# Four graph-attention layers on eight cores: the first weight loaded in halves, VectorE's small steps folded away, a new order

### What is the reference?

```python
def _layernorm(x, axis=-1, eps=1e-05):
    m = jnp.mean(x, axis=axis, keepdims=True)
    v = jnp.var(x, axis=axis, keepdims=True)
    return (x - m) / jnp.sqrt(v + eps)
...
    h = jnp.maximum(_layernorm(x, axis=-1), 0.0)
    x = x + _L0_gnn_ref(adj, h, ...)   # 4 heads: softmax(leaky(src + dst)) @ (h @ W1), + b1, elu; again with W2, one head
    h = jnp.maximum(_layernorm(x, axis=-1), 0.0)
    x = x + _L1_gnn_ref(h, adj, ...)   # v = h @ W.T + b; softmax(v A v.T, masked) @ v, elu
    h = jnp.maximum(_layernorm(x, axis=-1), 0.0)
    x = x + _L2_gnn_ref(h, adj, ...)   # softmax(leaky(src + dst)), the 16 largest of a row kept, @ (h @ W), elu
    h = jnp.maximum(_layernorm(x, axis=-1), 0.0)
    x = x + _L3_gnn_ref(h, adj, ...)   # softmax(leaky(src + dst)) @ (h @ w), elu
    return x
```

### What does the change do?

The first weight comes as two loads, half 1 ahead of everything else, and the adjacency comes as two loads. A third block of zero count and constant sum in the statistics yields variance plus epsilon out of the aggregation, so the separate addition goes. The first layer norm no longer divides by the deviation in GpSimd: VectorE takes the part above the mean, and the deviation is multiplied in with the bias. The dots use another VectorE instruction. The divisions by the row's sum in C and E move from VectorE to GpSimd. Layer 3 (D) no longer carries an added one in its values: its scores come out of the same ScalarE copy, and its ELU and residual are two VectorE steps as in layer 4 (E), instead of one of VectorE and one of GpSimd. All banks and the order of steps on all engines are new; of the latter only the beginning of TensorE's is shown. The six warm-up products stay six.

```diff
-    "warm": (0,), "bb1": (1,), "w1T0": (3,), "cf0": (6,), "w1T1": (2,), "cf1": (5,), "t1": (1,), "c": (3,),
...
+    "warm": (0,), "bb1": (1,), "w1T1": (0,), "cf1": (1,), "w1T0": (0,), "tr0": (2, 3, 0, 3, 0, 5, 0, 1), "t1": (4,),
...
-        w1_in = sb("w1_in", [P, KC * 2, HALF_HID])
+        w1_in = sb("w1_in", [P, 2, KC, HALF_HID])
-        stats = each("stats", [G, 6])
+        stats = each("stats", [G, 9])
         mv = each("mv", [G, 2])
-        nmean = each("nmean", [G])
...
-            return made, lambda part: w1_s[:, part, :, HALF_HID:HALF].rearrange("p (c t) n -> p t c n", t=2)[:, half, :, :]
+            return made, lambda part: w1_s[:, part, :, HALF_HID:HALF][:, half * KC:(half + 1) * KC, :]
...
+            def load_adj(half):
+                pairs = slice(half * G, (half + 1) * G)
+                graphs = slice(half * G * G, (half + 1) * G * G)
+                sp.dma_start(adj_s[:, pairs, :, :].rearrange("p q g n -> p (q g) n"), adj[:, graphs, :]).then_inc(sem(f"adj_in{half}"), 16)
...
+            load(w1_in[:, 1, :, :], w1[1], "w1_in1")
             load_x(0)
-            load(w1_in[:, :, :], w1, "w1_in")
+            load(w1_in[:, 0, :, :], w1[0], "w1_in0")
             load(wl_in[:, :, :], wl, "wl_in")
             load(alt_in[:, :, :], alt, "wl_in")
             load_x(1)
-            load(adj_s[:, :, :, :].rearrange("p q g n -> p (q g) n"), adj, "adj_in")
+            load_adj(0)
             load_x(2)
             load_x(3)
+            load_adj(1)
             load(w2_in[:, :, 0:DIM], w2, "w2_in")
...
-                pool.wait_ge(*done(f"nv{k}", u))
-                nc.gpsimd.tensor_tensor(rstd[:, p, g:g + 1], vare[:, p, g:g + 1], minus_half[:, :], ALU.pow)\
+                pool.wait_ge(*done(f"aggr{k}", u))
+                nc.gpsimd.tensor_tensor(rstd[:, p, g:g + 1], mv[:, p, g, 1:2], minus_half[:, :], ALU.pow)\
                     .then_inc(sem(f"pow{k}"), 1)
-
-            def normalise0(u):
-                p, g = where(u)
-                pool.wait_ge(*done("pow0", u))
-                pool.wait_ge(*done("nm0", u))
-                nc.gpsimd.tensor_scalar(norm[:, p, g, :], res[0][:, p, g, :], nmean[:, p, g:g + 1],
-                                        rstd[:, p, g:g + 1], ALU.add, ALU.mult).then_inc(sem("norm0"), 1)
 
...
-            def scale_exps(u):
-
-                p, g = where(u)
-                pool.wait_ge(*done("rdD", u))
-                nc.gpsimd.tensor_scalar(scaled_prob(p, g), prob(p, g), rden[:, p, g:g + 1], 1.0, ALU.mult, ALU.mult)\
-                    .then_inc(sem("psD"), 1)
+            def scale_exps(X, u):
+                p, g = where(u)
+                pool.wait_ge(*done(f"rd{X}", u))
+                nc.gpsimd.tensor_scalar(scaled_prob(p, g) if X == "D" else prob(p, g), prob(p, g), rden[:, p, g:g + 1], 1.0,
+                                        ALU.mult, ALU.mult).then_inc(sem(f"ps{X}"), 1)
...
-                once(pe, u, "w1l0", "w1l1", f"coefl{half}")
+                once(pe, u, f"w1l{half}", f"coefl{half}")
...
-                pe.wait_ge(*done({"B": "xn", "D": "scD", "E": "wcE"}[X], u))
+                pe.wait_ge(*done({"B": "xn", "D": "wcD", "E": "wcE"}[X], u))
...
             turn_w1(1)
-            turn_w1(0)
+            score_columns(1, after=("b1p", 0))
+            turn_w1(0, after=("w1tc1", 0))
             turn_norm(0, 0)
-            score_columns(1)
-            score_columns(0)
             turn_norm(0, 1)
-            values0(1, 0)
-            values0(0, 0, after=("b1p", 0))
-            values0(0, 1, after=("w1tc1", 0))
-            values0(1, 1, after=("w1tc0", 0))
-            turn_norm(0, 2, after=("lo0", 0))
+            bilinear_right()
+            score_columns(0, after=("lo0", 0))
+            values0(1, 0, after=("lo0", 1))
+            values0(1, 1, after=("t1c", 0))
+            values0(0, 0, after=("coefl0", 0))
+            values0(0, 1, after=("xbr", 0))
+            turn_norm(0, 2, after=("w1tc0", 0))
             scores0(0, after=("coefl1", 0))
-            scores0(1, after=("coefl0", 0))
-            turn_norm(0, 3, after=("lo0", 1))
-            bilinear_right(after=("xbl", 0))
...
-
                 p, g = where(u)
                 act.wait_ge(*done(f"pow{LAYER[X]}", u))
                 act.wait_ge(*done(f"w{X}", u))
-                if X == "D":
-                    act.wait_ge(*done("scD", u))
-                n = DIM if X == "D" else DIM + 2
-                nc.scalar.activation(val[:, p, g, 0:n], bank(f"w{X}", u)[:, 0:n], ACT.Copy, bias=1.0 if X == "D" else 0.0,
-                                     scale=rstd[:, p, g:g + 1]).then_inc(sem(f"wc{X}"), 1)
...
-                nc.scalar.activation(elu(p, g), bank(f"o{X}", u)[:, 0:DIM], ACT.Exp, bias=0.0 if X == "E" else -1.0)\
+                nc.scalar.activation(elu(p, g), bank(f"o{X}", u)[:, 0:DIM], ACT.Exp, bias=-1.0 if X == "C" else 0.0)\
...
-                return nc.vector.tensor_tensor_reduce(scratch, w, v, factor, 0.0, ALU.mult, ALU.add, into)\
-                    .then_inc(sem("dots"), 1)
+                return nc.vector.scalar_tensor_tensor(out=scratch, in0=w, scalar=factor, in1=v, op0=ALU.mult, op1=ALU.mult,
+                                                      accum_out=into).then_inc(sem("dots"), 1)
...
+                nc.vector.memset(stats[:, :, :, 6:8], 0.0)
+                nc.vector.memset(stats[:, :, :, 8:9], DIM * EPS)
...
-                nc.vector.bn_stats(stats[:, p, g, :], res[k][:, p, g, :]).then_inc(sem(f"stat{k}"), 1)
+                nc.vector.bn_stats(stats[:, p, g, 0:6], res[k][:, p, g, :]).then_inc(sem(f"stat{k}"), 1)
 
             def mean_and_variance(k, u):
                 p, g = where(u)
+                if k == 0:
+                    once(dve, u, "blank")
                 dve.wait_ge(*done(f"stat{k}", u))
                 nc.vector.bn_aggr(mv[:, p, g, :], stats[:, p, g, :]).then_inc(sem(f"aggr{k}"), 1)
-
-            def variance_and_eps(k, u):
-                p, g = where(u)
-                dve.wait_ge(*done(f"aggr{k}", u))
-                nc.vector.tensor_scalar(vare[:, p, g:g + 1], mv[:, p, g, 1:2], EPS, None, ALU.add).then_inc(sem(f"nv{k}"), 1)
-
-            def negative_mean0(u):
-                p, g = where(u)
-                dve.wait_ge(*done("aggr0", u))
-                nc.vector.tensor_scalar(nmean[:, p, g:g + 1], mv[:, p, g, 0:1], -1.0, None, ALU.mult).then_inc(sem("nm0"), 1)
 
...
                 dve.wait_ge(*done(name, u))
-                tt(val0(g, p)[:, half, :], bank(name, u)[:, 0:HALF], b1_s[:, half, :], ALU.add).then_inc(sem(("xbl", "xbr")[half]), 1)
+                dve.wait_ge(*done("pow0", u))
+                nc.vector.scalar_tensor_tensor(out=val0(g, p)[:, half, :], in0=bank(name, u)[:, 0:HALF],
+                                               scalar=rstd[:, p, g:g + 1], in1=b1_s[:, half, :],
+                                               op0=ALU.mult, op1=ALU.add).then_inc(sem(("xbl", "xbr")[half]), 1)
...
-            def score_values(u):
-                p, g = where(u)
-                dve.wait_ge(*done("pow2", u))
-                dve.wait_ge(*done("wD", u))
-                nc.vector.tensor_scalar(val[:, p, g, DIM:DIM + 2], bank("wD", u)[:, DIM:DIM + 2], rstd[:, p, g:g + 1], None,
-                                        ALU.mult).then_inc(sem("scD"), 1)
...
-            def positive_e(u):
-                p, g = where(u)
-                dve.wait_ge(*done("eE", u))
-                nc.vector.scalar_tensor_tensor(out=res[4][:, p, g, :], in0=bank("oE", u)[:, 0:DIM], scalar=0.0,
-                                               in1=res[3][:, p, g, :], op0=ALU.max, op1=ALU.add).then_inc(sem("mE"), 1)
-
-            def negative_e(u):
-                p, g = where(u)
-                dve.wait_ge(*done("mE", u))
-                new = res[4][:, p, g, :]
+            def positive(X, u):
+                p, g = where(u)
+                k = LAYER[X]
+                dve.wait_ge(*done(f"e{X}", u))
+                nc.vector.scalar_tensor_tensor(out=res[k + 1][:, p, g, :], in0=bank(f"o{X}", u)[:, 0:DIM], scalar=0.0,
+                                               in1=res[k][:, p, g, :], op0=ALU.max, op1=ALU.add).then_inc(sem(f"m{X}"), 1)
+
+            def negative(X, u):
+                p, g = where(u)
+                dve.wait_ge(*done(f"m{X}", u))
+                new = res[LAYER[X] + 1][:, p, g, :]
                 nc.vector.scalar_tensor_tensor(out=new, in0=elu(p, g), scalar=1.0, in1=new, op0=ALU.min, op1=ALU.add)\
-                    .then_inc(sem("tE"), 1)
-
+                    .then_inc(sem(f"t{X}"), 1)
+
+            make_ones()
             blank_constants()
```

More of the change, by code:

```diff
@@ L489, in turn_w1 @@
                 pe.wait_ge(*done("ident", 0))
-                pe.wait_ge(sem("w1_in"), 16)
+                pe.wait_ge(sem(f"w1_in{half}"), 16)
                 for hh in range(HALF_HEADS):
@@ new lines, in _ @@
+            turn_norm(0, 5)
+            values0(0, 3)
```

(153 more changed lines are left out.)

1075 lines of the change are left out of this document (444 added, 631 removed), and 24 rows, old and new, of tables (BANK, GROUPS).

### Where does the old version spend its time?

How to read it: one execution, slowest core, us unless ns; L and a number is a source line. 1 busy time by engine, 2 the same in 40 slices (tenths; PEclk the granted TensorE clock), 3 DMA queues, 4 the chain that set the end, 5 groups by cost and what they waited for, 6 DMA issues and landing times.

```text
span 133.3 us, 2814 instructions; the slowest of 8 cores (131.1 to 133.3 us)
## 1 busy us (share of the span) xinstructions
PE 118.6 (89%) x800; PEld 105.5 (79%) x800; DVE 106.5 (80%) x451; ACT 88.7 (67%) x319; POOL 66.7 (50%) x95
## 2 busy tenths in 40 slices
PE   5709999999999997999999999999999979889760
PEld 4209998998998997999999999989898756768530
DVE  1034569999998999579874959999899999996962
ACT  3206107999979998754355485496777778898860
POOL 3033036957394649874350627665365876445000
PEclk9975569999999999999999999999999999999997
DMA  4899961000000000000000000000000000011113
GB/s 65 136 331 377 322 222 45 0 7 0 0 2 5 0 0 0 0 5 2 0 0 5 2 0 0 5 0 0 2 0 5 0 0 0 2 43 43 61 57 118
DMA packets 3969, 6.22 MB, mean 47 GB/s; under 512 B 625, under 2 KB 2673, under 8 KB 3826
## 3 DMA queue, kind: packets, MB, share of 16 engines
q1 hardware_dynamic: 3664, 6.03, 14.9%
q10 hardware_dynamic: 290, 0.01, 0.1%
HBM read 4.99 MB, written 1.05 MB: 45 GB/s over the span
## 4 chain that ended last, share of the span: by engine, by line
PE 41%; DVE 32%; ACT 11%; DMA 7%; issue 5%; POOL 2%; SPq 0%; DVEq 0%; ACTq 0%
PE ps L460 33%; DMA w_in<-in_w 7%; DVE scratch L1245 6%; DVE nmax L1360 3%; DVE stats L1311 3%; DVE work L1234 2%; ACT work L1025 2%; ACT val L1009 2%; DVE work L1467 2%; ACT work L985 2%; PE ps L560 2%; PE ps L549 2%; DVE split L1377 1%; DVE norm L1338 1%; PE ps L493 1%
## 5 line engine op out<-in xcount | busy, mean ns | idle before, releaser
L325 POOL TENSOR_TENSOR rstd<-vare,minus_half 128x1 f32<-128x1 f32 x32 | 18.0, 577 | 25.3 <-DVE vare L1321 25.3
L460 PE MATMUL ps<-w_s,split 128*128 128x260 f32 (+1 forms) x192 | 27.8, 299 | 0.2 <-DVE split L1377 0.2
L460 PEld LDWEIGHTS ps<-w_s,split 128*128 128x128 f32 x192 | 25.5, 199 | 0.6 <-issue 0.4
L460 PE MATMUL ps<-val,work 128*128 128x256 f32 x64 | 18.3, 391 | 0.8 <-DVE res L1473 0.4
L1311 DVE BATCH_NORM_STATS2 stats<-res 128x6 f32<-128x256 f32 x32 | 12.8, 416 | 6.3 <-DMA res<-in_x 6.2
L460 PE MATMUL ps<-w_in,hTf 128*128 128x258 f32 x64 | 16.5, 386 | 0.8 <-ACT hTf L954 0.8
L364 POOL TENSOR_TENSOR res<-res,work 128x256 f32<-128x256 f32 x16 | 11.7, 739 | 5.6 <-DVE work L1467 5.4
L460 PEld LDWEIGHTS ps<-w_in,hTf 128*128 128x128 f32 x64 | 11.5, 190 | 3.2 <-issue 1.9
L350 POOL TENSOR_TENSOR split<-work,split 128x512 fp32r<-128x512 f32 x8 | 10.6, 1327 | 6.7 <-DVE split L1390 6.7
L968 ACT ACTIVATE work<-work,nmax 128x128 f32<-128x128 f32 x32 | 12.6, 427 | 0.8 <-DVE nmax L1360 0.8
L460 PEld LDWEIGHTS ps<-val,work 128*128 128x128 f32 x64 | 10.5, 189 | 1.9 <-DVE res L1473 0.6
(11 more groups left out here) (114 smaller groups left out, 307.3 us busy)
## 6 DMA issues: line engine op xcount, KB each, us to landing
res<-in_x SPq DMA_DIRECT2D x4, 256.0 KB, 9.0
w_in<-in_w SPq DMA_DIRECT2D x2, 512.0 KB, 9.9
rows_s<-in_rows SPq DMA_DIRECT2D x1, 1024.0 KB, 12.6
out<-res SPq DMA_DIRECT2D x8, 128.0 KB, 1.7
adj_s<-in_adj SPq DMA_DIRECT2D x1, 512.0 KB, 9.9
w_in<-in_w SPq DMA_DIRECT2D x2, 256.0 KB, 12.2
wl_in<-in_wl SPq DMA_DIRECT2D x1, 256.0 KB, 6.5
alt_in<-in_alt SPq DMA_DIRECT2D x1, 256.0 KB, 9.4
```

What stands on the lines that cost most here:

```text
L325: nc.gpsimd.tensor_tensor(rstd[:, p, g:g + 1], vare[:, p, g:g + 1], minus_half[:, :], ALU.pow)\
L460: return nc.tensor.matmul(out_, lhsT, rhs, start=start, stop=stop)
```

### How long did it take before?

| engine | busy us | share of span | instructions |
|---|---|---|---|
| TensorE, products | 118.6 | 89% | 800 |
| TensorE, weight loads | 105.5 | 79% | 800 |
| VectorE | 106.5 | 80% | 451 |
| ScalarE | 88.7 | 67% | 319 |
| GpSimd | 66.7 | 50% | 95 |
| span of the profiled execution | 133.3 | | |
| time, median of 3 runs | 135.22 | | |

### What did the forecast say?

TensorE was taken to bound the middle, a load the start, and VectorE 90 to 120 us. Start 2.0, VectorE's load 2.0, GpSimd minus 0.3, orders and banks 0.8 sum to 4.5 us: 130.7 us, range 127.3 to 134.3.

### What happened to the run time?

Change in run time: +1.4%.

The change made the kernel slower, by 1.4%. In the runs made side by side the kernel after took 137.43 us (136.78 to 137.63) and the kernel before 135.39 us; the ratio is 1.0144, with a 95% interval of 1.0102 to 1.0185. The profiled execution of the kernel after spans 135.6 us on its slowest core (133.4 to 135.6 us over the cores).

The account below looks back on a forecast made before the run.

Parts of the forecast that it names:

- The early start: Kernel start: half the weight loaded first lets TensorE's first turn begin near 7.7 us, 2.6 us earlier; 2.0 us kept.
- the stretch from 90 to 120 us: Late stretch taken as bound by VectorE; only there was its removed work to reach the end, a quarter, 2 us.
- stays at its lower level for an equally long stretch: Granted clock after work resumes at the start: if its low stretch is equally long, it is paid as before, only earlier.
- The load taken off VectorE: VectorE: variance steps, divisions, dots and scalings go, differences and ELU halves come; net 8 us less, 2 us at the end.
- the dots: VectorE's dots: the change was to take perhaps 3 of their 9.8 us.
- the 32 that were summed to 4.3 us: VectorE's variance steps: their removal was to take 4.3 us of its work.
- the second ELU step of D: Layer 3 on VectorE: eight second ELU halves at 413 ns each, within about 6.6 us of added work.
- The longer divisions on GpSimd: GpSimd gains sixteen divisions, each longer than VectorE's 274 ns; a longer chain, mostly covered, 0.3 us given back.
- the rival that they queue there and TensorE waits: Layers 2 and 4: divisions queue in GpSimd's fixed order, TensorE waits, all gains go, 136.5 us; no separate chance, slower 0.08.
- The new orders and banks: All engines: the new orders of steps and the new banks were taken to gain 0.8 us.
- The stretch of 100 to 110 us: Late stretch before the change: VectorE has no idle time, TensorE is busy 9.02 of 10 us.

### Why was the prediction wrong?

The forecast was 130.7 us, faster by 4.5 us, with 134.3 us as the upper end; the kernel took 137.43 us and its kernel before 135.39 us. The time went the other way.

The main cause: the folded steps (the new variance, the first layer norm without its division, the dots, the divisions on GpSimd, and layer 3 without the added one) cost time where they were to gain it. With the folded steps and the new loads in the banks and orders of the kernel before, the kernel took 139.29 us; with the new loads alone it took 135.99 us beside it. So the folds cost 3.3 us there, the new loads 0.4 us (within the noise), and the new orders and banks gave 1.6 us back, which leaves, up to rounding, the 2.0 us that were measured.

Two things that the folds did are shown, and neither is all of it. First, they took no load off VectorE. Its busy time was to fall by 8 us; with the folds in the old orders it rose from 106.6 to 108.0 us, and in the kernel after it is 111.0 us against 106.5 us before. The larger part of that last rise is not the folded steps themselves: counted once, the steps removed and added nearly cancel (-7.4 and +6.8 us), while VectorE's normalisation of layer 2 and its casts, held up by GpSimd's operations in the new order, are 5.4 us. Second, the folds made chains longer: in the old orders about 1.3 us came back when TensorE's scores of layer 3 waited for a 214 ns VectorE step again and not for ScalarE's copy of 258 columns.

What VectorE's time costs in the new order can be estimated from two runs: with the sixteen divisions put back on VectorE its busy time was 4.8 us higher and the kernel 2.6 us slower; with GpSimd made to wait in six cases until VectorE's normalisation was through, its busy time was 2.3 us lower and the kernel about 0.9 us faster. At 0.4 to 0.5 us for each, 4.5 us of it would be worth 1.8 to 2.4 us. That this is near the 2.0 us measured does not prove the account: in the old orders, with layer 3 as before, VectorE was busy 106.6 us, no more than in the kernel before, and the kernel was 3.0 us slower all the same.

Point by point:

- The early start: the first turn 2.6 us earlier, of which 2.0 us were kept. The first part came as forecast: the half weight was there at 3.9 us, and TensorE's first turn moved from 9.0 to 6.1 us, as the median of the cores. Its worth did not come. With the new loads alone the kernel took 135.99 us against 135.62 us: the second half came at 9.8 us, the clock came back at 18.4 and 18.8 us on the two cores that have it on record (before 18.1 to 18.8 us), and the products with the features began at 16.25 us, as before. In the kernel after, the bilinear product of layer 2 filled the gap, the clock came back at 14.7 us, and TensorE was 1.7 us of work ahead at 20 us. At 40 us it was even: between 30 and 40 us VectorE has no idle time, before as after. The forecast let VectorE bound the stretch from 90 to 120 us only.
- The clock, which "stays at its lower level for an equally long stretch" once work resumes. It did not: on cores with a record the low stretch lasted 6.8 us (7.9 to 14.7 us) instead of 10.3 us (8.5 to 18.8 us). What this gave is in the 1.7 us above, and was lost with it.
- The load taken off VectorE: 8 us net, of which a quarter, 2 us, was to reach the end. This is the step that failed: VectorE's busy time rose by 4.5 us, and the folds alone cost 3.3 us. Four sizes in it were off. First, the dots: their mean of 657 ns was read as the instruction's own cost, but the old and the new instruction both take 0.42 us and 0.08 us when nothing disturbs them; the rest of the mean, then and now, is hold-ups by GpSimd (cases of 1.0 to 1.55 us). The instruction was worth nothing. Second, steps of 0.14 us on 128x1 overlap their neighbours: three variance steps of the kernel before took 0.27 us in all, and the 32 that were summed to 4.3 us are worth 2.4 us of busy time, counted once. Third, the second ELU step of D, the part above the mean and the longer bias step (475 ns for 411 ns) came to that engine at nearly full length. Fourth, the new order sets VectorE's normalisation right behind GpSimd's longer operations: 862 ns for 404 ns, 3.7 us in all by the records, and the casts 623 ns for 453 ns, 1.4 us.
- The longer divisions on GpSimd, priced at 0.3 us, and the rival that they queue there and TensorE waits. The rival did not happen: with the divisions back on VectorE the kernel was 2.6 us slower, and TensorE waited only 0.6 us for GpSimd's divisions in the kernel after. The cost of 0.3 us by itself was not measured, since that edit also moves VectorE's work. In the old orders the same edit changed nothing clear of the noise (+4.0 against +3.7).
- The new orders and banks, taken at 0.8 us. The direction was right and the size too small: the folded kernel is 2.0 us slower than the kernel before with the new orders and 3.7 us with the old ones, so the orders are worth 1.6 us, although they also hold VectorE up as said above. They hide the longer way of layer 3's scores: to undo that fold in the new order changed nothing (+2.4 against +2.0).
- The stretch of 100 to 110 us, on which the forecast leaned, did improve (TensorE busy 9.89 us, before 9.02). Since earlier stretches had got worse by more, it did not matter.

What stays open: of the 3.3 us that the folds cost in the old orders, about 1.3 us is the scores of D. Bringing back D's ELU, or the divisions, gained nothing, each tried without the other. About a third of the loss is there by 40 us, in a stretch where VectorE has no idle time and now does the part above the mean that GpSimd did before; the rest comes behind 95 us, where VectorE is not fully busy. Neither the fold of layer 1, nor the new variance, nor the dots' instruction was undone by itself. The old-order kernels also have folded steps in lists that were made for others. No kernel had the new orders without the folds, so that the folds cost as much there is not shown. And the loss of the kernel after between 60 and 95 us is argued from VectorE's load and only in part isolated (0.9 us).

### What carries over to other kernels?

Before counting a removed step as time won, compare its start with its neighbour's end, and compare the mean of a group with its undisturbed case: a mean far above that is time held up, which need not go when the instruction is replaced. Moving a step to an engine that bounds a stretch, or behind a longer producer, can cost more than the steps removed beside it. Where VectorE waits for a small result of GpSimd, look at what GpSimd begins next: here that made VectorE's step 1.36 us long in place of 0.41 us.

### What did the runs show of the hardware?

Layer 2's normalisation on VectorE, which reads and writes only SBUF, was held up by GpSimd's operations of 128x512 and 128x256, and not by its powers of 128x1. It took 0.41 us inside such a power, in the kernel after (start, length in us, engine, line, operation):

```profile
62.69 0.41 DVE L1319 TENSOR_SCALAR norm<-res,mv,rstd 128x256 f32<-128x256 f32 x1
...
62.10 1.07 POOL L331 TENSOR_TENSOR rstd<-mv,minus_half 128x1 f32<-128x1 f32 x2 [0.32 <-DVE mv L1314]
```

The same step took 1.36 us when it began 0.07 us behind a GpSimd subtraction of 1.28 us. A lead of 0.07 us thus decided over 0.95 us, and it did so alike on all eight cores (means of 861 to 863 ns). When GpSimd was made to wait, all eight cases took 0.37 to 0.41 us.

The granted clock was low for a shorter time in the kernel after. On core 0 of the kernel after it was at 1.2 GHz from 7.9 to 14.7 us, with TensorE busy 5.30 of the 6.60 us from 8.0 us on; on core 2 of the kernel before from 8.5 to 18.8 us, with TensorE busy 8.45 of the 10.10 us from 8.6 us on. The eight bilinear products show both levels: 3.62 us from 11.52 us on, on a core whose first clock record (2.4 GHz) is of 15.2 us; 2.89 us from 12.73 us on, where the clock rose at 14.7 us; and 1.89 us from 22.07 us on in the kernel before, at a granted clock of 1.00. A 1.00 at the start of a trace can thus mean that nothing was recorded there.
